# Diagonals of B made on GpSimd in the projection stage and kept in DRAM, in a selective-scan layer on eight cores

### What does this kernel compute?

```python
x = _rmsnorm(resid, norm_w)
skip = x @ skip_w.T
x = x @ in_w.T
x = jax.nn.silu(_causal_depthwise_conv(x, conv_w, conv_b))
A = -jnp.exp(A_log)
delta = jax.nn.softplus(x @ wd1.T @ wd2.T + wd2_b)
Bm = x @ wb.T
Cm = x @ wc.T
def step(h, inp):                       # selective scan
    xt, dt, bt, ct = inp
    h = jnp.exp(dt[..., None] * A) * h + (dt * xt)[..., None] * bt[:, None, :]
    return (h, jnp.einsum('ben,bn->be', h, ct))
y = (y + x * W_D) * jax.nn.silu(skip)
return resid + y @ out_w.T
```

### What does the change do?

In `project`, TensorE transposes B of each finished group of tiles into spare columns of a PSUM tile, ScalarE copies it to `bt_sb`, and GpSimd makes one diagonal product per channel tile, each of all tokens of the group for one state. They are 128 partitions (tokens of a tile) by 64 columns per tile, and are stored to the DRAM tensor `sBd`. The last group's products are made by VectorE at the start of the following stage, into buffers of that stage that are used later, and stored from there. Both scans load `Bd` from `sBd`, each half of a tile's tokens to both halves of the partitions. B itself is no longer stored, loaded or transposed in the scans, and VectorE's diagonals there are gone. A line of "..." marks what is left out.

```diff
-    sB = di("sB", [NS, L], BF16)
+    sBd = di("sBd", [128, NS, L // 128, 64], BF16)
     sC = di("sC", [NS, L], BF16)
...
+        dg = [sb(f"c3_dg{j}", [128, NS, 7 * 64], BF16) for j in range(2)]
...
                 def store_bc(sp, g):
                     t0, gs = groups[g][3], groups[g][2] * 128
                     sp.wait_ge(c_dl.sem, 2 * g + 1)
-                    sp.dma_start(out=sB[:, t0:t0 + gs], in_=bcb[DTR:DTR + NS, 0:gs]).then_inc(st_b.up(16), 16)
                     sp.dma_start(out=sC[:, t0:t0 + gs], in_=bcb[DTR + NS:, 0:gs]).then_inc(st_b.up(16), 16)
+
+                def store_diagonals(sp, g):
+                    nt, a0 = groups[g][2], groups[g][3] // 128
+                    sp.wait_ge(c_dg.sem, NS * (g + 1))
+                    sp.dma_start(out=sBd[:, :, a0:a0 + nt, :].rearrange("p n a k -> p n (a k)"),
+                                 in_=dg[g % 2][:, :, 0:nt * 64]).then_inc(st_d.up(16), 16)
 
...
                         store_x(sp, n)
+                    if n - ET - 1 in turn_at:
+                        store_diagonals(sp, turn_at[n - ET - 1])
                     if n == ET:
...
                     if n >= ET + 3 and (n - 3) % ET == 0:
                         store_bc(sp, (n - 3) // ET - 1)
-                for s in st_x + [st_b] + stored:
+                store_diagonals(sp, NG - 2)
+                for s in st_x + [st_b, st_d] + stored:
...
+                def turn_b(pe, n, g):
+                    pe.wait_ge(c_dl.sem, 2 * g + 1)
+                    for j in range(groups[g][2]):
+                        mi = pe.transpose(spare(n, g)[:, 32 * j:32 * j + 32], bcb[DTR:, j * 128:(j + 1) * 128],
+                                          eye_sb[DTR:DTR + 2 * NS, DTR:DTR + 2 * NS])
+                    return mi
...
+                    if n in turn_at:
+                        mi = turn_b(pe, n, turn_at[n])
                     mi.then_inc(c_x.up())
...
+                turn_b(pe, NU - 1, NG - 1).then_inc(c_bt.up())
...
+                def take_b(act, n, g):
+                    if g > 0:
+                        act.wait_ge(c_dg.sem, NS * g)
+                    nt = groups[g][2]
+                    act.activation(out=bt_sb[:, 0:nt, :],
+                                   in_=spare(n, g).rearrange("p (j m) -> p j m", m=2 * NS)[:, :, 0:NS],
+                                   func=AF.Copy).then_inc(c_be.up())
...
+                def diagonal(pool, g, i):
+                    nt = groups[g][2]
+                    if g == 0 and i == 0:
+                        pool.wait_ge(c_e2.sem, 1)
+                    if g > 1 and i == 0:
+                        pool.wait_ge(st_d.sem, 16 * (g - 1))
+                    pool.tensor_tensor(dg[g % 2][:, i, 0:nt * 64].rearrange("p (j k) -> p j k", k=64),
+                                       eye2_sb[:].unsqueeze(1).broadcast_to((128, nt, 64)),
+                                       bt_sb[:, 0:nt, i].unsqueeze(-1).broadcast_to((128, nt, 64)),
+                                       ALU.mult)._wait_ge(c_be.sem, g + 1).then_inc(c_dg.up())
...
+    def load_diagonals(sp, Bd, q, a0, nt, b0, b1, sem):
+        for h in range(2):
+            j0, j1 = (b0 + 1 - h) // 2, (b1 + 1 - h) // 2
             for r in range(2):
+                sp.dma_start(out=Bd[64 * r:64 * r + 64, 4 * q:4 * q + 4, h, j0:j1, :].rearrange(
+                    "p n j k -> p n (j k)"), in_=sBd[64 * h:64 * h + 64, 4 * q:4 * q + 4, a0 + j0:a0 + j1, :].rearrange(
+                        "p n j k -> p n (j k)")).then_inc(sem.up(16), 16)
+
+    def late_diagonals(v, group, rows, sem):
+        nt = group[2]
+        for i in range(NS):
+            v.tensor_tensor(rows[i // 4].rearrange("p (n j k) -> p n j k", j=nt, k=64)[:, i % 4, :, :],
+                            eye2_sb[:].unsqueeze(1).broadcast_to((128, nt, 64)),
+                            bt_sb[:, 0:nt, i].unsqueeze(-1).broadcast_to((128, nt, 64)),
+                            ALU.mult).then_inc(sem.up())
+
+    def store_late(sp, group, rows, ready, sem):
+        nt, a0 = group[2], group[3] // 128
+        for q in range(4):
+            sp.wait_ge(ready.sem, 4 * (q + 1))
+            sp.dma_start(out=sBd[:, 4 * q:4 * q + 4, a0:a0 + nt, :].rearrange("p n j k -> p n (j k)"),
+                         in_=rows[q].rearrange("p (n m) -> p n m", n=4)).then_inc(sem.up(16), 16)
+
+    def prefix_state(T, late):
...
+        Bd = sb("pf_Bd", [128, NS, 2, NB // 2, 64], BF16)
...
-                d_sync(sp)
...
                     sp.dma_start(out=xct[:], in_=sxc[et * 128:(et + 1) * 128, 0:T]).then_inc(
                         b_ld.up(16), 16)
+                    if et == 0:
+                        for q in range(4):
+                            load_diagonals(sp, Bd, q, 0, NB // 2, 0, NB // 2, b_bd[q])
+                        store_late(sp, late, rows, d_dg, d_st)
+                        for q in range(4):
+                            load_diagonals(sp, Bd, q, 0, NB // 2, NB // 2, NB, b_be)
+                sp.wait_ge(d_st.sem, 64)
 
             @blk.tensor
...
-                    if et == 0 and n == 0:
-                        pe.wait_ge(b_bd.sem, (t0 + CW) // 64)
+                    if et == 0:
+                        if c == 0:
+                            pe.wait_ge(b_bd[n // 4].sem, 64)
+                        elif n == 0:
+                            pe.wait_ge(b_be.sem, 256)
...
+                                       Bd[:, n, tb % 2, tb // 2, :], start=True, stop=True)
...
+                            act.wait_ge(d_st.sem, 64)
...
-                def diagonal(v, tb):
-                    v.tensor_tensor(Bd[:, tb, :, :], eye2.unsqueeze(1).broadcast_to((128, NS, 64)),
-                                    bt[:, tb, :].unsqueeze(-1).broadcast_to((128, NS, 64)),
-                                    ALU.mult).then_inc(b_bd.up())
...
+                late_diagonals(v, late, rows, d_dg)
...
-                for tb in range(B1):
-                    diagonal(v, tb)
                 v.wait_ge(b_k.sem, 4)
...
-                        if et == 0 and g < NS - 2:
-                            for tb in range(B1 + g * (NB - B1) // (NS - 2), B1 + (g + 1) * (NB - B1) // (NS - 2)):
-                                diagonal(v, tb)
...
+                def load_B(sp, w, q):
+                    if late and q == 0 and w // ET == NCK - 1:
+                        sp.wait_ge(d_st.sem, 64)
+                    nt = width(w) // 128
+                    load_diagonals(sp, Bd, q, tokens(w).start // 128, nt, 0, 2 * nt, s_bd[q])
+
...
                 load_x(sp, 0)
                 for q in range(4):
+                    load_B(sp, 0, q)
                     load_C(sp, 0, q)
                 load_skip_weights(sp, 0)
                 load_xr(sp, 0)
                 load_x(sp, 1)
+                if late:
+                    store_late(sp, late, rows, d_dg, d_st)
                 for w in range(U):
...
+                            sp.wait_ge(s_u.sem, NS * w + 4 * (q + 1))
+                            load_B(sp, w + 1, q)
                             sp.wait_ge(s_hc.sem, NS * w + 4 * (q + 1))
                             load_C(sp, w + 1, q)
...
-                        pe.wait_ge(s_bd.sem, w // ET * NS + n + 1)
+                        pe.wait_ge(s_bd[n // 4].sem, 64 * (w // ET + 1 + (first > 0)))
...
-                for n in range(NS):
-                    diagonal(v, 0, n)
+                if late:
+                    late_diagonals(v, late, rows, d_dg)
+                    v.wait_ge(d_st.sem, 64)
                 for k in range(U * NS):
...
-                    if n == NS - 1 and w % ET == ET - 1 and w + 1 < U:
-                        for m in range(NS):
-                            diagonal(v, w // ET + 1, m)
```

More of the change, by code:

```diff
@@ L130, in build_nc @@
     halo_sb = sbp("halo_sb", [128, ET * 3])
+    eye2_sb = sbp("eye2_sb", [128, 64], BF16)
+    bt_sb = sbp("bt_sb", [128, 7, NS], BF16)
     open_tensors = []
@@ L823, in project, with spare @@
         st_b = Sem(nc, "c_st_b")
+        c_e2 = Sem(nc, "c_dve_eye2")
+        c_bt = Sem(nc, "c_pe_bt")
+        c_be = Sem(nc, "c_act_bt")
+        c_dg = Sem(nc, "c_pool_diag")
+        st_d = Sem(nc, "c_st_diag")
+        turn_at = {ET * (g + 1) + 4: g for g in range(NG - 1)}
+        def spare(n, g):
+            return ps_x[n % 3][:, GM:GM + 16 * groups[g][2]].bitcast(BF16)
         def gsize(n):
@@ L923, in take @@
                     if g > 0:
-                        act.wait_ge(st_b.sem, 32 * g)
+                        act.wait_ge(st_b.sem, 16 * g)
                     act.activation(out=bcb[DTR:, 0:gs], in_=ps_a[DTR:, 0:gs], func=AF.Copy).then_inc(c_dl.up())
@@ L931, in _ @@
                         keep(act, n)
+                        if n in turn_at:
+                            take_b(act, n, turn_at[n])
                         first_tap(act, n)
@@ L936, in _ @@
                         take(act, (n - 2) // ET - 1)
+                act.wait_ge(c_bt.sem, 1)
+                take_b(act, NU - 1, NG - 1)
```

(53 more changed lines are left out.)

### Where does the old version spend its time?

How to read it: one execution, slowest core, us unless ns; L and a number is a source line. 1 busy time by engine, 2 the same in 40 slices (tenths; PEclk the granted TensorE clock), 3 DMA queues, 4 the chain that set the end, 5 groups by cost and what they waited for, 6 DMA issues and landing times. The chain is left out here.

```text
span 3086.9 us, 64202 instructions; the slowest of 8 cores (3064.5 to 3086.9 us)
## 1 busy us (share of the span) xinstructions
PE 2040.5 (66%) x23758; PEld 1347.7 (44%) x23758; DVE 2615.4 (85%) x2663; ACT 2290.4 (74%) x3135; POOL 1806.9 (59%) x1553
## 2 busy tenths in 40 slices
PE   1223389997899735666666676664676676577777
PEld 1122255554444425555555565553343333344443
DVE  6988857665888779998998999897999999998984
ACT  6978855554555547899889889985888888688882
POOL 6989821111444453334434533415999999889983
PEclk9999999999999856686776667676888989888988
DMA  5668644446433210100100010005211110222222
GB/s 205 240 195 258 213 147 148 137 137 219 160 131 118 107 38 20 37 20 20 34 23 20 19 38 20 20 2 98 84 35 26 26 38 24 62 83 72 68 85 91
DMA packets 114313, 271.32 MB, mean 88 GB/s; under 512 B 35056, under 2 KB 39440, under 8 KB 111952
## 3 DMA queue, kind: packets, MB, share of 16 engines
q1 hardware_dynamic: 101264, 222.29, 22.4%
q0 software_dynamic: 12736, 44.83, 4.7%
HBM read 186.35 MB, written 80.74 MB: 87 GB/s over the span
## 5 line engine op out<-in xcount | busy, mean ns | idle before, releaser
L1656 DVE TENSOR_TENSOR_SCAN s_hb<-s_ab,h_sb,s_psu 128x896 f32<-128x896 f32 (+1 forms) x512 | 820.5, 1662 | 63.1 <-PE s_psu L1442 47.5
L1227 DVE SCALAR_TENSOR_TENSOR pf_E<-pf_E,pf_psu 128x1344 f32<-128x1344 f32 x512 | 776.2, 1552 | 92.0 <-PE pf_psu L1110 44.3
L1697 POOL TENSOR_TENSOR s_hcb<-s_hb,s_Crep 128x896 bf16<-128x896 f32 (+1 forms) x512 | 766.1, 1529 | 46.2 <-DVE s_hb L1656 43.7
L1170 ACT ACTIVATE pf_E<-pf_D,A_sb 128x1344 f32<-128x1344 f32 x512 | 705.1, 1424 | 92.4 <-DVE pf_E L1227 88.5
L1110 PE MATMUL pf_psu<-pf_Bd,pf_dxT 128*128 128x64 bf16 x10752 | 540.9, 220 | 290.1 <-DVE pf_E L1227 285.6
L1110 PEld LDWEIGHTS pf_psu<-pf_Bd,pf_dxT 128*128 128x128 bf16 x10752 | 484.2, 115 | 365.7 <-issue 363.9
L1617 ACT ACTIVATE s_ab<-s_dt,A_sb 128x896 f32<-128x896 f32 (+1 forms) x512 | 439.1, 871 | 43.5 <-DVE s_hb L1656 41.8
L1180 POOL TENSOR_SCALAR pf_dt<-pf_dt 128x512 f32<-128x512 f32 x96 | 127.2, 1325 | 470.4 <-ACT pf_dt L1135 468.9
L1442 PE MATMUL s_psu<-s_Bd,s_dxT 128*128 128x64 bf16 x5632 | 278.5, 203 | 185.5 <-DVE s_hb L1656 172.9
L1442 PEld LDWEIGHTS s_psu<-s_Bd,s_dxT 128*128 128x128 bf16 x5632 | 237.7, 104 | 332.8 <-issue 312.9
L1452 PE MATMUL s_psy<-s_hcb,eye_sb 128*128 128x512 bf16 (+1 forms) x768 | 267.1, 414 | 33.4 <-POOL s_hcb L1697 32.0
(11 more groups left out here) (149 smaller groups left out, 3930.0 us busy)
## 6 DMA issues: line engine op xcount, KB each, us to landing
w_xl<-x_pre SPq DMA_DIRECT2D x42, 512.0 KB, 5.5
sxc<-c_xc SPq DMA_DIRECT2D x48, 448.0 KB, 2.5
pf_xct<-sxc SPq DMA_DIRECT2D x16, 1344.0 KB, 6.1
w_x<-wg SPq DMA_DIRECT2D x22, 512.0 KB, 4.8
w_xl<-x_own SPq DMA_DIRECT2D x22, 512.0 KB, 5.3
w_x<-wu SPq DMA_DIRECT2D x22, 512.0 KB, 3.8
w_x<-wdn SPq DMA_DIRECT2D x16, 512.0 KB, 4.8
f_wl<-inwT POOLq DMA_DIRECT2D x16, 512.0 KB, 5.0
```

Source lines behind the costliest of these rows:

```text
L1170: act.activation(out=Eb[k % 4][:], in_=Db[et % 2][:, t0:t0 + CW], func=AF.Exp, scale=A_sb[:, col:col + 1])._wait_ge(b_cs.sem, et + 1).then ...
L1227: v.scalar_tensor_tensor(Eb[k % 4][:], Eb[k % 4][:], 1.0, ps_u[k % 2][:, 0:CW], ALU.mult, ALU.mult, accum_out=acc[:, col, c:c + 1])._wait_ ...
L1656: v.tensor_tensor_scan(hb[k % 4][:, 0:width(w)], ab[k % 4][:, 0:width(w)], ps_u[k % 2][:, 0:width(w)], h0_sb[:, col:col + 1], ALU.mult, AL ...
L1697: pool.tensor_tensor(hcb[k % 4][:, 0:wd], hb[k % 4][:, 0:wd], Crep[:, n, 0:wd], ALU.mult)._wait_ge(s_h.sem, k + 1).then_inc(s_hc.up())
```

### How long did it take before?

| what | value |
|---|---|
| time, median of 3 runs | 3086.84 us (3086.34 to 3089.39) |
| profiled execution, own time | 3088.75 us |
| profiled execution, span of the slowest core (core 3, odd) | 3086.9 us |
| spans of the odd cores | 3082.1 to 3086.9 us |
| spans of the even cores | 3064.5 to 3071.4 us |
| core 3, VectorE / ScalarE / TensorE / GpSimd busy | 85% / 74% / 66% / 59% |
| core 3, mean DMA traffic | 88 GB/s |

### What happened to the run time?

The edit hardly moved the run time (-0.33%).

The changed kernel took 3082.08 us (median of 10 runs) beside 3089.35 us for the kernel before in the same comparison. The ratio is 0.9967, 95% interval 0.9956 to 0.9979: a gain of 0.33%, small and clear of noise. In the profiled executions odd cores went from 3082.1 to 3086.9 us down to 3071.3 to 3073.9; even cores from 3064.5 to 3071.4 us to 3063.8 to 3071.4. The changed kernel's profiled execution was the fastest of its ten (3075.5 us).

A forecast was written before the change was run, and what follows sets the result against it. VectorE was taken to bound both scans where the change acts. Odd cores summed to -18 us (about 3069), even cores to about -8 (3063); with spread for the later of eight cores, 3074 us, range 3054 to 3092.

The forecast's parts named there:

- Prefix of the odd cores: Odd cores' prefix scan: 21 VectorE diagonals of 1.2 us gone save 25 us; GpSimd held up costs 8 us.
- Own scan's start on odd cores: Second scan's start, odd cores: token load queued behind 3.7 MB of diagonals, 10 to 16 us, charged at 10.
- Chunk borders: Borders between chunks: diagonals leaving VectorE save 11 us on odd cores, 35 on even cores after late loads.
- Even cores' start: Even cores' first scan: later projection end and late group's stores behind all loads, 22 to 32 us later.
- the odd cores' sum: Odd cores' whole run: -25 + 8 + 10 - 11 = -18 us, ending at about 3069 us.
- the even cores' -8: Even cores' whole run: borders' gain against the later start, about -8 us, ending at 3063 us.
- The rival that would have made it slower: Diagonals load at half rate: even cores' first scan 45 us later, odd cores stall 30; about 3100 us; slower 0.17.

### Why was the prediction right, and where its terms were off?

- The main cause of the outcome: on the odd cores, which end last, the VectorE diagonals gone from the prefix's first steps gave 18.8 us, the freed start of the own scan 11.9 and the chunk border 7.2; but the token load, now behind 3.7 MB of diagonals in the same queue, took 21.9 back before the seventh scan (TensorE's first product with the tokens stands ahead of that scan's input), and the projection and the rest of the prefix 4.7. What is left is 11.1 us on the odd cores of the profiled executions, 8.5 on the mean over executions, and 0.33% of the kernel's time by the ratio (the medians went from 3089.35 to 3082.08 us). The gains are read from the two traces, and no run takes them one by one; that queue order takes part of them back was shown by runs: with the token load moved up in the changed kernel the odd cores ended 13.6 us earlier, and with nothing but 4.2 MB moved ahead of the tokens in the kernel before they ended 7.2 us later (9.3 on the mean over executions).
- The forecast was 3074 us, range 3054 to 3092, faster by some 13 us; it was faster by less, 3082.08 us, 7.3 us less by the medians and some 10 by the ratio.
- Prefix of the odd cores, forecast 25 us saved by the diagonals that leave and 8 lost because VectorE's products of the last group would hold GpSimd up: the sum was nearly right, by luck, since both terms were too large by 6 to 7 us. Only 20 of the 21 products stood behind the first step, at a pitch of 1.13 us, and the steps without them wait 0.3 to 0.7 us for TensorE, so 18.8 us came. The loss to GpSimd was 1 us (9.40 us for six operations in place of 8.36).
- Own scan's start on odd cores, charged at 10 us for the token load behind the diagonals: measured 10.0 net, from 11.9 gained and 21.9 lost. This term decided the size of the gain. The Trainium skill, DMA: Bandwidth & Descriptors, section Queues, rings and completion order, says that each DMA engine takes the descriptors of a ring in order; the traces agree: the tokens, issued behind x, the diagonals and C, landed behind them, and with their load put ahead of half of the diagonals and C TensorE's first product with them came 19.5 us sooner after the first scan.
- Chunk borders, forecast -11 on odd and -35 on even cores: -7.2 and -33.9. The products are off the path, as forecast, and late loads cost the odd cores some of it (round the border of core 3, TensorE waited 6.2 us for diagonals and GpSimd 6.0 us for C).
- Even cores' start, forecast 22 to 32 us later: 35.9. The main part is the stores of the last group's diagonals behind all loads; the scans write into the buffers that these stores empty, and VectorE waited 46.81 us for them. With only these stores moved up the first scan came 29.6 us earlier, and 8 us of that lasted, since the tokens then came late.
- The failed step is thus one of size: the odd cores' sum was -18 and came out at -11.1 in the profiled executions and -8.5 on the mean over executions, the even cores' -8 and came out at +0.7 and +5.5. In the profiled executions the odd cores' miss lies in the chunk border (3.8 us), the later end of the projection (2.4 us, not in the sum) and the rest of the prefix (2.3 us, cause open), the even cores' chiefly in the late stores. The cause of the even cores' further 5 us on the mean stays open, since the traces are of single executions.
- The rival that would have made it slower (diagonals loaded at half the rate assumed) did not come about by its condition: in the prefix they came in at 220 to 230 GB/s, and the term had been worked out from a load of 1344 KB in 6.1 us, which is 226; in the own scan diagonals and C together moved 212 GB/s (core 3, 2100 to 2120 us). The stall of 30 us at the token load that it foretold for odd cores nearly came all the same, 26.33 us on core 3, but the scan before it had started 11.9 us sooner.

### What carries over to other kernels?

Work taken off the bottleneck engine and turned into a load is paid in the queue that the load joins: list what stands behind it, and when each of those is first wanted. Queue loads in the order of first use, in parts, and put a store that frees buffers ahead of loads that are wanted later. Here the order of one stage's loads and stores was worth 0.56% of the time (0.9967 to 0.9911), beside the 0.33% that the change had shown without it.

### What did the runs show of the hardware that was not expected?

VectorE's bf16 products with two SBUF inputs do not hold every GpSimd operation alike. A GpSimd product of two tensors that came up while sixteen of them ran took 10.40 us (12.1 to 12.2 on the other odd cores) and 2.07 alone, and ended 2 us after the last. GpSimd's minimum with a constant, one tensor in, went on beside them: 1.74 us each in place of 1.48, while every third VectorE product took 0.96 us in place of 0.55. The Trainium skill, SBUF — State Buffer, section Who interferes with whom, says that a VectorE instruction with two SBUF inputs contends with a GpSimd instruction that reads SBUF, and that the contention is an exclusive lock on the shared ports. The turns of the second case agree with that; that the first operation waited through some eight VectorE instructions in a row does not follow from it, and no run here tells why.

The queue's rate was not one number. In the own scan's start of the kernel before, on core 3, where C, the same rows sent to all 128 partitions, made up most of the traffic from 2097 to 2120 us, the mean was 121 GB/s with the DMA engines busy, and the tokens after it came at some 400; the diagonals in the prefix at 220 to 230. What a load carries is not all of it: from the first issue of C to its last landing, the queue moved 131 to 134 GB/s on the odd cores and 195 to 202 on the even cores, whose loads of C have the same shape. No run here tells why.
